# ScalarE scales the weights in setup, image 0 computes its plane tiles first, and the row maxima are spread differently among the 3x3 rows

## The diff under test

In setup, ScalarE multiplies the weight rows by their factors (`w_apply`) in place of GpSimd, which keeps only the sums of taps. The group `qkv` of bottleneck 0 now comes ahead of the two plane groups. Image 0's group norm is planned earlier, layer 1's steps mostly one group later, the eight `l1_weights` matmul chains are divided between groups 8 and 9 and the time behind them in four pieces, and `l1_unit` becomes a step of its own behind `r_operands`.

Image 0's `cv1` tiles run in the order m = 2, 3, 0, 1 (those of m = 2, 3 feed the planes of the first 3x3), and their epilogues are planned one to three tiles behind the matmuls. The load of image 2's `x` follows.

In every image the eight maxima ahead of the late k and v projections are placed earlier: in bottleneck 0 one follows each 3x3 piece from the first on; in bottleneck 1 the four opening pieces are followed by 1, 2, 2, 1 maxima. The query projection (1, 1) moves from attention step 4 to step 8.

```diff
-                  ("c3", (0, 0), 1, CH, TAPS), ("c3", (0, 1), 1, CH, TAPS), ("qkv", (0,), 6, CH, 1),
+                  ("qkv", (0,), 6, CH, 1), ("c3", (0, 0), 1, CH, TAPS), ("c3", (0, 1), 1, CH, TAPS),
...
             plan_group_scale(0)
+            plan("w_apply", 0)
+            plan_group_scale(1)
             plan("l1_keys")
-            plan_group_scale(1)
             plan("l1_row", 0)
             for g in range(len(GROUPS)):
                 plan_group_banks(g)
+                if g + 1 < len(GROUPS) and not by_plane(g + 1):
+                    plan("w_apply", g + 1)
+                if g == 1:
+                    plan_gn(0, 0, "gn_var")
                 if g + 2 < len(GROUPS):
                     plan_group_scale(g + 2)
+                    if by_plane(g + 2):
+                        plan("w_apply", g + 2)
...
-                if g < 2:
-                    plan("l1_row", g + 1)
+                if g == 0:
+                    plan("l1_row", 1)
+                    plan("gn_stats", 0, 0)
+                    plan("l1_row", 2)
+                    o_ring.take()
+                    plan_gn(0, 0, "gn_mean")
                 if g == 1:
-                    plan("l1_ranks")
-                    plan("gn_stats", 0, 0)
-                    plan_gn(0, 0, "gn_mean")
-                if g == 2:
-                    plan_gn(0, 0, "gn_var")
                     for t in range(CT):
                         plan("norm", 0, 0, t, wide_ring.take(("dve_lo", ("norm", 0, 0, t))))
+                if g == 2:
+                    plan("l1_ranks")
+                if g == 3:
                     plan("l1_masks")
-                if 3 <= g < 3 + CT:
-                    plan("l1_rows", g - 3)
-                if g == 4:
+                if 4 <= g < 4 + CT:
+                    plan("l1_rows", g - 4)
+                if g == 5:
                     plan("bn_tables")
-                if g == 7:
-                    plan("l1_weights")
-                if g == 8:
-                    plan("r_operands")
+                if g >= 8:
+                    for c in range(2):
+                        plan("l1_weights", 2 * (g - 8) + c)
+            plan("r_operands")
+            plan("l1_unit")
...
-            for m in range(CT):
+            for m in (range(CT) if i else (2, 3, 0, 1)):
                 for n in range(2):
                     yield "cv1", i, m, n, *plan_tile("cv1", i, m, n)
...
-        AMONG = {0: ("q", 0, 1), 4: ("q", 1, 1)}
+        AMONG = {0: ("q", 0, 1), 8: ("q", 1, 1)}
...
-                for k in range(HT):
-                    plan_conv(i, b, 1, 1, 0, k)
+                plan_conv(i, b, 1, 1, 0, 0)
                 next(maxima)
+                plan_conv(i, b, 1, 1, 0, 1)
+                next(maxima)
+                piece("q", 1, 0)
                 plan_conv(i, b, 1, 1, 1, 0)
                 next(maxima)
-                piece("q", 1, 0)
+                piece("k", 1, 0)
                 plan_conv(i, b, 1, 1, 1, 1)
                 next(maxima)
-                piece("k", 1, 0)
                 plan_conv(i, b, 1, 1, 2, 0)
                 next(maxima)
                 conv_end(1, 1)
                 next(ahead, None)
                 next(maxima)
+                m1_silu(1, 1)
                 piece("v", 0)
-                m1_silu(1, 1)
                 next(maxima)
+                m1_split(1, 1)
                 piece("v", 1)
-                m1_split(1, 1)
-                next(maxima)
                 next(maxima)
...
                 for quarter, _ in enumerate(plan_conv_begin(i, b, 1, 1)):
-                    next(maxima)
+                    for _ in range((1, 2, 2, 1)[quarter]):
+                        next(maxima)
                     if quarter == 1:
                         piece("q", 1, 0)
                         piece("k", 1, 0)
-                next(maxima)
                 plan_conv(i, b, 1, 1, 2, 0)
                 next(maxima)
                 conv_end(1, 1)
                 next(maxima)
-                piece("v", 0)
                 m1_silu(1, 1)
                 m1_split(1, 1)
-                next(maxima)
+                piece("v", 0)
                 piece("v", 1)
...
-        for step in plan_cv1(0):
-            plan(*step)
-            plan("cv1_out", *step[1:])
-            plan("cv1_lo", *step[1:])
-            if step[2] >= HT:
-                plan_sums(0, 0, step[2] - HT, step[3], step[5])
-                plan_sums_lo(0, 0, step[2] - HT, step[3])
+        first, first_tiles = [], plan_cv1(0)
+        for at in range(2 * CT + 3):
+            if at < 2 * CT:
+                for tile in islice(first_tiles, 1):
+                    first.append(tile[1:])
+                    plan(*tile)
+            for kind, late in (("cv1_out", 1), ("cv1_lo", 2)):
+                if 0 <= at - late < 2 * CT:
+                    plan(kind, *first[at - late])
+            if 2 <= at < 2 + CT:
+                i, m, n, use, w = first[at - 2]
+                plan_sums(0, 0, m - HT, n, w)
+            if 3 <= at < 3 + CT:
+                i, m, n, use, w = first[at - 3]
+                plan_sums_lo(0, 0, m - HT, n)
...
+                elif kind == "w_apply":
+                    g, = a
+                    e.wait_ge(*dve_small.at("f", g))
+                    name, at, rows, cols, taps = GROUPS[g]
+                    src = stage[g % 3][:, 0:rows * cols * taps].rearrange("p (m n) -> p m n", m=rows)
+                    for m in range(rows):
+                        ins = e.activation(src[:, m, :], src[:, m, :], ACT.Copy, scale=row[:, g % 3, 3, m:m + 1])
+                    ins.then_inc(*act_cast.up("scaled", g))
...
-                    for m in range(rows):
-                        ins = e.tensor_scalar(src[:, m, :], src[:, m, :], row[:, g % 3, 3, m:m + 1], 0.0, ALU.mult, ALU.add)
-                    if (name, at[0]) == ("c3", 0):
-                        small(ins, "scaled_taps", g)
+                    if by_plane(g):
+                        e.wait_ge(*act_cast.at("scaled", g))
```

More of the change, by code:

```diff
@@ L331, in build, with by_plane @@
         setup_ring = Ring(6)
+        def by_plane(g):
+            return GROUPS[g][0] == "c3" and GROUPS[g][1][0] == 0
         def plan_group_scale(g):
@@ L858, in tensor @@
                     once(got_stage[g % 3], g)
-                    once(pool_small, "scaled", g)
+                    if by_plane(g):
+                        once(pool_small, "tap_sums", g)
+                    else:
+                        once(act_cast, "scaled", g)
                     until_free(use)
@@ L863, in tensor @@
                         for q in range(q0, q0 + qs):
-                            by_plane = (name, at[0]) == ("c3", 0)
-                            if by_plane:
+                            if by_plane(g):
                                 cols, (dy, unit_at) = slice(q // UNITS * P, (q // UNITS + 1) * P), divmod(q % UNITS, PLANES)
@@ L883, in tensor @@
                     once(dve_small, "gn_mean", 0, 0)
+                    once(dve_small, "gn_var", 0, 0)
                     if m:
@@ L889, in tensor @@
                 elif kind == "l1_weights":
[L890 to L899, removed]
+                    c, = a
+                    once(act_cast, "one_hot", CT - 1)
+                    once(dve_small, "l1_split", CT - 1)
+                    for j in range(2):
+                        if c:
+                            e.wait_ge(*act_cast.at("w_l1", c - 1, j))
+                        for t in range(CT):
+                            ins = e.matmul(ps_o[:, j, :], v_split[:, t, j, c * P:(c + 1) * P], one_hot16[:, t, :], start=t == 0, stop=t == CT - 1)
+                        ins.then_inc(*o_full.up("w_l1", c, j))
+                elif kind == "l1_unit":
                     e.wait_ge(*act_cast.at("w_l1", CT - 1, 0))
@@ L1086, in scalar @@
                     g, k, bank, use = a
-                    if g == 3 and k == 0:
+                    if by_plane(g) and not by_plane(g - 1) and k == 0:
                         e.wait_ge(*sent_c3.at(1))
@@ L1105, in scalar @@
                     e.activation(v_split[:, m, 0, :], wf, ACT.Copy).then_inc(*act_cast.up("l1_hi", m))
+                elif kind == "w_apply":
[6 more added lines that the diff above has]
+                    ins.then_inc(*act_cast.up("scaled", g))
                 elif kind == "l1_weights":
[L1107 to L1110, removed]
+                    c, = a
+                    for j in range(2):
+                        e.wait_ge(*o_full.at("w_l1", c, j))
+                        e.activation(w_l1[:, j, c, :], ps_o[:, j, :], ACT.Copy).then_inc(*act_cast.up("w_l1", c, j))
                 elif kind == "setup_end":
@@ L1246, in vector @@
                     if g >= 3:
-                        e.wait_ge(*pool_small.at("scaled", g - 3))
+                        e.wait_ge(*act_cast.at("scaled", g - 3))
                     e.wait_ge(*got_stage[g % 3].at(g))
@@ L1318, in vector @@
```

(17 more changed lines are left out.)

## The program it belongs to

```python
def bot_attention(x, qkv_w, rw, rh):              # 4 heads of 64 channels, 1024 positions
    qkv = conv2d(x, qkv_w, 0).reshape(b, 3, HEADS, HD, hw)
    q, k, v = (qkv[:, 0], qkv[:, 1], qkv[:, 2])
    r = (rw + rh).reshape(1, HEADS, HD, hw)
    logits = jnp.einsum('bhdi,bhdj->bhij', q, k + r) * HD ** (-0.5)
    a = jax.nn.softmax(logits, axis=-1)
    return jnp.einsum('bhij,bhdj->bhdi', a, v).reshape(b, c, h, w)

t = cbs(x, cv1_w, cv1_bn, 0)                      # 1x1, 512 -> 512, batch norm and SiLU
ys = [t[:, :C], t[:, C:]]
for i in range(N):                                # N = 2 bottlenecks of C = 256 channels
    yi = ys[-1]
    z = cbs(yi, m_cv1_w[i], m_cv1_bn[i], 1)       # the 3x3 convolution
    z = bot_attention(z, m_qkv_w[i], m_rw[i], m_rh[i])
    z = jax.nn.silu(bn_eval(conv2d(z, m_cv2_w[i], 0), m_cv2_bn[i]))
    ys.append(yi + z)
layer0 = cbs(jnp.concatenate(ys, axis=1), cv2_w, cv2_bn, 0)

x = x + layer0(_gn(x))
x = x + layer1(_gn(x))                            # layer 1: 1x1 with conv * t_gain * mask, then the channel order p[p]
```

## Baseline

| what | value |
|---|---|
| time, median of 3 | 3157.91 us |
| profiled execution, own time | 3157.68 us |
| its span in the trace | 3156.0 us |
| PE busy | 2889.9 us (92%) |
| DVE busy | 1962.5 us (62%) |
| ACT busy | 1716.2 us (54%) |
| POOL busy | 1150.8 us (36%) |
| mean granted TensorE clock | 0.979 of full |

### One profiled run, no edit

The page is one execution under the profiler, slowest core; times in us unless marked ns, Lnnn a source line. Parts: engine busy times, 40 slices in busy tenths (PEclk is TensorE's granted clock), DMA queues, the critical chain, the costliest instruction groups (busy, mean ns, idle before and its releaser), DMA issues.

```text
span 3156.0 us, 62539 instructions
## 1 busy us (share of the span) xinstructions
PE 2889.9 (92%) x27616; PEld 1582.0 (50%) x27616; DVE 1962.5 (62%) x2612; ACT 1716.2 (54%) x2148; POOL 1150.8 (36%) x818
## 2 busy tenths in 40 slices
PE   2588999999999999989999999999999899999997
PEld 2354454554545545644546545455455444465453
DVE  7756565765667565665657656675656746566464
ACT  1337384373735656464753838356564647538382
POOL 4326161253424442351612524244322526115151
PEclk7789999999999999999999999999999999999998
DMA  5100000201010010100102010110101001010001
GB/s 166 74 28 31 30 13 28 84 2 41 12 64 38 2 41 28 54 32 1 42 28 84 2 40 12 49 52 2 41 25 58 31 1 41 28 58 2 1 9 47
DMA packets 35903, 111.99 MB, mean 35 GB/s; under 512 B 12976, under 2 KB 15024, under 8 KB 32944
## 3 DMA queue, kind: packets, MB, share of 16 engines
q1 hardware_dynamic: 35632, 107.98, 9.5%
HBM read 85.69 MB, written 22.28 MB: 34 GB/s over the span
## 4 chain that ended last, share of the span: by engine, by line
PE 71%; ACT 12%; DVE 10%; issue 4%; POOL 3%; DMA 0%; POOLq 0%; ACTq 0%; DVEq 0%
PE ps_u L836 39%; PE ps_u L1004 11%; PE ps_u L850 8%; PE ps_o L1025 3%; PE ps_u L978 3%; ACT ps_u L1193 3%; DVE row_max L1440 3%; ACT wide L1193 3%; PE ps_o L1026 3%; PE ps_o L1027 2%; POOL y_rest L1581 1%; ACT probs L1197 1%; POOL z L1581 1%; ACT qk L1172 1%; DVE o_nat L1460 1%
## 5 line engine op out<-in xcount | busy, mean ns | idle before, releaser
L1440 DVE TENSOR_REDUCE row_max<-ps_u 128x2 f32<-128x1024 f32 x512 | 619.0, 1222 | 240.6 <-PE ps_u L978 240.5
L1603 POOL TENSOR_TENSOR probs<-wide,probs 128x1024 f16<-128x1024 f32 x256 | 545.2, 2130 | 182.1 <-ACT probs L1197 171.4
L1004 PE MATMUL ps_u<-qk 64*128 64x512 f16 x3072 | 418.8, 378 | 62.4 <-ACT wide L1193 20.4
L1070 ACT ACTIVATE wide<-ps_u,par_t 128x512 f32<-128x512 f32 x224 | 173.8, 776 | 536.5 <-PE ps_u L836 497.3
L1025 PEld LDWEIGHTS ps_o<-v_ext,probs 128*128 128x128 f16 x4096 | 375.0, 96 | 161.5 <-issue 135.8
L1025 PE MATMUL ps_o<-v_ext,probs 128*128 128x65 f16 x4096 | 431.8, 193 | 0.9
L1026 PE MATMUL ps_o<-v_ext,probs 128*128 128x64 f16 x4096 | 429.2, 195 | 0.0
L1027 PE MATMUL ps_o<-v_ext,probs 128*128 128x65 f16 x4096 | 426.6, 191 | 0.0
L836 PE MATMUL ps_u<-y_pad,w_c 128*128 128x512 f16 x1728 | 394.1, 383 | 0.0
L1214 DVE SCALAR_TENSOR_TENSOR wide<-wide 128x512 f32<-128x512 f32 x256 | 176.9, 693 | 335.1 <-ACT wide L1071 311.0
L1026 PEld LDWEIGHTS ps_o<-v_ext,probs 128*128 128x128 f16 x4096 | 380.6, 97 | 6.2
(11 more groups left out here) (213 smaller groups left out, 4410.0 us busy)
## 6 DMA issues: line engine op xcount, KB each, us to landing
w_c<-w_c_dram SPq DMA_DIRECT2D x7, 3072.0 KB, 10.0
w_c<-w_c_dram SPq DMA_DIRECT2D x8, 2304.0 KB, 8.8
xn<-in_x_dram SPq DMA_DIRECT2D x32, 512.0 KB, 6.1
o_nat<-in_x_dram SPq DMA_DIRECT2D x64, 256.0 KB, 2.6
out_dram<-qk SPq DMA_DIRECT2D x32, 512.0 KB, 2.6
w_c_dram<-w_c SPq DMA_DIRECT2D x1, 3072.0 KB, 9.9
qk<-in_L_conv_m_cv_w_dram SPq DMA_DIRECT2D x2, 1152.0 KB, 5.8
probs<-in_L_conv_m_cv_w_dram SPq DMA_DIRECT2D x2, 1152.0 KB, 9.1
```

The costliest lines, as they stand in the source:

```text
L1004: ins = e.matmul(ps_u[:, use.slot + q, :], lhsT, rhs, start=k == 0, stop=k == 3)
L1440: e.reduce_max(row_max[:, g % 2, :, it, half], ps_u[:, use.slot:use.slot + 2, :], axis=AX.X).then_inc(*dve_max.up(i, b, g, half, it))
L1603: e.tensor_tensor(p_part(s, 1), wide[:, w.slot, :], p_part(s, 0), ALU.subtract).then_inc(*pool_lo.up("p", i, b, s))
```

## Forecast, written ahead of the run

TensorE bounds the whole span (92% busy), setup a chain through VectorE with TensorE taking turns. Setup 11, cv1 11 and maxima 13 us sum to 35 us off, 3123 us, range 3103 to 3145 us.

## On the chip

Run time went down by 1.5%.

The changed kernel takes 3110.51 us (median of four runs, 3110.35 to 3110.83) against 3157.9 us: 47.4 us less, a ratio of 0.985 with a 95% interval of 0.9833 to 0.9868. Its profiled execution has a span of 3108.4 us.

The account below looks back on a forecast made before the run.

Parts of the forecast that it names:

- Setup: In setup, earlier norm, scaling on ScalarE and divided products take off half of 21.4 us of idle VectorE: 11 us.
- VectorE's own work stays: In setup, the change leaves VectorE's own work as it is; only half of its 21.4 us idle is counted.
- Plane tiles first and late epilogues in cv1: Image 0's cv1: the 3x3 follows TensorE's last cv1 tile, about 23.6 us in place of 35.3 us; 11 us off.
- Maxima earlier: In 16 bottlenecks, VectorE is free sooner for z's epilogue; a quarter of 51.9 us of TensorE waits goes: 13 us.
- The query at step 8: In attention, the move shifts the same work; the 13.2 us wait for queries and keys stays: 0 us.
- The way to the other side: Paired maxima outrun VectorE's reduces, two 1.4 us waits per bottleneck, 45 us against 22 us gained: 3181 us; slower 0.04.

## Looking back

### Why the prediction held, and where its steps missed

- **The outcome.** The kernel fell from 3157.9 to 3110.5 us, 47.4 us. The forecast was 35 us less, 3123 us, with a range of 3103 to 3145 us. The main cause is in two nearly equal halves: 24.0 us from setup and image 0's cv1, where TensorE had stood idle behind VectorE, ScalarE and GpSimd, and 23.5 us from 16 bottlenecks, in which TensorE waits less for PSUM banks and for VectorE, and keeps its clock. The largest single step that the forecast had wrong is the query's, 12.5 us in place of 0; the misses of the other steps (1.1 us too much, 3.1 us too little, 1.3 us too much) nearly cancel.
- **Setup, 11 us forecast, 9.9 us measured: the size is right, by luck in part.** The forecast was half of 21.4 us of idle VectorE, in two stretches, and "VectorE's own work stays". The first stretch filled (busy 7.5 of 20 us before, 18.4 after), as the group norm's 1.03 us on GpSimd no longer stands behind a scaling and four tap operations. The second kept its idle time (8.9 and 8.0 of 14 us) beside layer 1's products on TensorE, and a load of weights, 11.96 us long, came onto the chain at 106 us. Over all of setup VectorE's idle time fell by 4.4 us only (44.7 to 40.3 us). The other 5.5 us came from its busy time (114.95 to 109.45 us), 1.3 us of them by small steps that moved behind setup. So "VectorE's own work stays" failed: a TENSOR_TENSOR of 128x512 elements took 0.69 us with GpSimd idle and 2.55 us beside a scaling on GpSimd. With the scaling alone put back on GpSimd the same 206 VectorE instructions took 116.97 us, and the kernel 3116.1 us, 5.6 us more. The new order alone, on the kernel before, gave 3.4 us.
- **Plane tiles first and late epilogues in cv1, 11 us forecast, 14.1 us measured.** The mechanism is right: 96 matmuls in one piece of 22.43 us, with the 3x3 right behind. From the first cv1 matmul to the first full run of 3x3 matmuls, where the sum ended, it took 35.3 us before and 23.9 us after, 11.4 us less. The sum left out what follows: these 132 matmuls took 17.30 us before and 14.58 us after, as the granted clock in their 16 us was 0.83 before and 1.00 after. Undoing only the late epilogues took 3117.8 us, 7.3 us more; undoing the order as well 3125.3 us, 14.7 us more.
- **Maxima earlier, 13 us forecast, 11.7 us measured: the mechanism held in half of the bottlenecks.** It was to take a quarter of 51.9 us of waits for row maxima and for the second half of z, in each of 16 bottlenecks. In each second bottleneck TensorE's wait for z fell from 1.27 to 0.70 us, as forecast, and the stretch from the last 3x3 tile to the first logits is 0.79 us shorter, 6.3 us in all. In each first bottleneck the stretch is equal (29.86 and 29.82 us): one wait for row maxima is only exchanged for others. What came off there, 5.4 us, is mostly a fall of the clock to half for 3.4 us, in three images before, in five with the old places put back, and in none after, at some 1.6 us each. The forecast did not see it. The named waits themselves are 50.4 us after, 7.4 us of them new ones of the query at step 8. The kernel with the old places took 3125.9 us, 15.4 us more, 2.5 us of which lie in setup by its trace.
- **The query at step 8, 0 us forecast, 12.5 us measured: this step failed.** It read that the move shifts the same work, so that the wait for queries and keys, 13.2 us, stays. That wait was not for the query's values. It was that of the next step's logits for the PSUM banks that the query's product held while ScalarE copied it, 0.94 us in 14 bottlenecks, and 2.46 us in two others, where the query had pushed the logits onto banks that VectorE still read. At step 8 the query itself waits 0.46 us for a bank that a row maximum frees, and the logits behind it do not wait. Steps 4 to 8 took 2.18 us less (3.7 us in the two) and steps 8 to 12 1.59 us more. With the query alone put back at step 4 the kernel took 3125.5 us, 15.0 us more, and 14.0 us of that lie in these steps.
- **The way to the other side** (pairs of maxima outrun VectorE, 45 us) did not come: the stretch of the second bottleneck, where the pairs are, got shorter.
- **The parts overlap.** The four parts undone one by one (the query 15.0, the maxima 15.4, cv1 14.7 and the scaling 5.6 us) and setup's new order alone (3.4 us) sum to 54 us, 7 us more than the whole. The traces with the query, the maxima, and cv1 put back reach the first cv1 matmul 2.3, 2.5 and 2.9 us later than the changed kernel, though nothing of setup differs in them, and that is about the excess. VectorE is busy for the same 109.5 us there; TensorE had a lower clock in setup (0.75, 0.73 and 0.71 of full against 0.76), and its same matmuls were busy for 66.9, 68.2 and 70.1 us against 64.7 us. So some 2 to 3 us of each of these three are no part of the cause. Why the clock in setup differs was not tried.

How a fall of the clock looks, in the windows view of the kernel before, on image 1 (first the fall alone, then the whole stretch from the last 3x3 tile to the first logits), and the same stretch after:

```profile
613.60:617.00 3.40, 3.40 (x15) 1.83 (x13) 1.80 (x2) 0.69 (x1) 0.00 (x0) 0.50 0.00 0
...
592.00:623.60 31.60, 26.76 (x186) 15.66 (x186) 23.07 (x27) 12.31 (x21) 10.74 (x8) 0.95 0.19 75
```

```profile
565.90:595.80 29.90, 25.40 (x186) 15.10 (x186) 22.72 (x27) 12.19 (x21) 10.76 (x8) 1.00 0.21 80
```

### What to carry to other kernels

A wait that is put down to a copy names who freed the bank, not what the waiting work reads: before moving a piece of work is counted as neutral, look which buffer the next step takes, and who holds it. Where tiles of one product feed the next stage unequally, do those that feed it first, and plan epilogues a tile or two late; the two were worth 7 us each here. Waits that can't be removed may still be worth spreading. And where VectorE bounds a stretch, look at how long its instructions take beside GpSimd's work, before its own work is taken as fixed.

### What was not expected of the hardware

TensorE's clock, at its upper level (2.4 GHz) through the images, fell to half (1.2 GHz) for 3.4 us at a time in some images and not in others of the same kernel, right after waits of 1.39, 1.07 and 1.18 us that stand within about 6 us ahead of the k projection. These three waits stand in all 24 images of the kernel before, of the one with the maxima put back, and of the one with the new setup alone, and the clock fell behind them in 3, 5 and 3 of eight; it cost 1.5 to 1.7 us each time. In the 40 images of the five runs with the waits spread it fell in none at that place. That the clump of waits is needed for the fall rests on these counts, and what decides it from image to image stays open. The Trainium skill, "TensorE: Matmul & The Clock Gate", section "Part 1: The HAM clock gate", says that the throttled clock is the default and activity releases it; the falls behind idle time agree.

Some instructions of VectorE took much longer while GpSimd worked: the same TENSOR_TENSOR of 128x512 elements took 0.69 us with GpSimd idle and 2.55 us beside a scaling. Not all kinds did: a batch-norm statistics instruction of 128x512 elements took 0.69 us with GpSimd idle and 0.68 us beside its work.
